# Token routing with raw logits kept expert by token, inverse roots turned in their place, and pooling of raw tokens that are centred in the experts' stage

## The edit

- Raw logits: the gate is now the stationary operand (64 columns) and 512 tokens stream, one half of the tokens into PSUM partitions 0 to 63 and the other into 64 to 127. These eight matmuls come behind all the turns of the tokens. ScalarE copies them to `raw`.
- VectorE copies each token's inverse root over 64 experts (`each`); TensorE turns these to expert by token, and VectorE multiplies them with `raw` into `product`, to which ScalarE adds the bias.
- All eight chunks of the next image's channel statistics, and not only four, are now taken before the selection. `sq` is made after `low_lo`.
- GpSimd no longer normalizes the tokens. `selT` is written by VectorE (not ScalarE) as the turned selection times `each`, and pooling multiplies it (64 columns stationary) with raw tokens, each half into its own PSUM partitions. The two halves are copied, and one matmul with `pairs` adds and turns them.
- In `experts` one matmul with a matrix of 1/128 takes the channel mean of the pooled vectors, and it is subtracted.

The hunk with the names of semaphores is left out.

```diff
--- before.py
+++ after.py
...
@@ -369,10 +369,10 @@
             down = first.xg[:, 1:IMG + 1:2, 0:IMG:2]
             inside = slice(1, 1 + LOW)
             nc.vector.tensor_copy(first.low_hi[:, inside, inside], down).then_inc(sem("parts_ready"), 1)
-            nc.vector.tensor_tensor(first.sq[:, inside, inside], down, down, ALU.mult).then_inc(sem("squares_ready"), 1)
             dve.wait_ge(sem("parts_ready"), 1)
             nc.vector.tensor_tensor(first.low_lo[:, inside, inside], down, first.low_hi[:, inside, inside].bitcast(f32),
                                     ALU.subtract).then_inc(sem("parts_ready"), 1)
+            nc.vector.tensor_tensor(first.sq[:, inside, inside], down, down, ALU.mult).then_inc(sem("squares_ready"), 1)
 
         def shift_columns(act):
 
@@ -527,7 +527,10 @@
                 w = sbt("w2s", [P, NT])
                 y = sbt("y2", [P, NT])
                 t = sbt("t2", [P, NT])
-                scaledT = sbt("scaledT", [P, HT, 2, E])
+                each = sbt("each", [P, HT, 2, E])
+                raw = sbt("raw", [P, TOK // 2])
+                product = sbt("product", [P, TOK // 2])
+                halves = sbt("halves", [P, P])
                 logit = sbt("logit", [P, TOK // 2])
                 prob = sbt("prob", [P, TOK // 2])
                 rest = sbt("rest", [P, TOK // 2])
@@ -566,17 +569,17 @@
                                 j = 4 * g + r
                                 last = nc.tensor.transpose(ps[:, g % 4, r * P:(r + 1) * P], X[:, j * P:(j + 1) * P], ident[:])
                             last.then_inc(sem("ln_tr"), 1)
-                            for r in range(4):
-                                j = 4 * g + r
-                                last = nc.tensor.matmul(ps[:, 4 + j // 8, (j % 8) * E:(j % 8 + 1) * E], X[:, j * P:(j + 1) * P], wgT[:],
-                                                        start=True, stop=True)
-                            if g % 2:
-                                last.then_inc(sem("raw_logits"), 1)
+
+                        for k in range(4):
+                            for h in range(2):
+                                at = h * (TOK // 2) + k * BANK
+                                last = nc.tensor.matmul(ps[h * E:(h + 1) * E, 4 + k, :], wgT[:], X[:, at:at + BANK], start=True, stop=True)
+                            last.then_inc(sem("raw_logits"), 1)
 
                         for k in range(HT):
-                            if k % 8 == 0:
-                                pe.wait_ge(sem("tokens_scaled"), 2 + k // 8 * 2)
-                            last = nc.tensor.transpose(ps[:, k // 4, (k % 4) * P:(k % 4 + 1) * P], scaledT[:, k].rearrange("p h e -> p (h e)"), ident[:])
+                            if k % 4 == 0:
+                                pe.wait_ge(sem("roots_spread"), k // 4 + 1)
+                            last = nc.tensor.transpose(ps[:, k // 4, (k % 4) * P:(k % 4 + 1) * P], each[:, k].rearrange("p h e -> p (h e)"), ident[:])
                             if k % 4 == 3:
                                 last.then_inc(sem("logits_ready"), 1)
 
@@ -586,6 +589,7 @@
                         nc.tensor.transpose(ps[:, 5, 0:8], swapped[:], ident[0:8, 0:8]).then_inc(sem("best_back"), 1)
                         pe.wait_ge(sem("probs_ready"), 1)
                         nc.tensor.matmul(ps[:, 6, 0:1], pairs[:], zsum[:], start=True, stop=True).then_inc(sem("sums_paired"), 1)
+                        group_statistics(pe)
 
                         for k in range(HT):
                             if k % 4 == 0:
@@ -597,13 +601,13 @@
                         for k in range(HT):
                             if k % 4 == 0:
                                 pe.wait_ge(sem("kept_sel"), k // 4 + 1)
-                            pe.wait_ge(sem("tokens_normed"), HT + k + 1)
                             for h in range(2):
-                                last = nc.tensor.matmul(ps[:, 4, 0:E], tok[:, HT * h + k, :], selT[:, k, h, :],
-                                                        start=(k == 0 and h == 0), stop=(k == HT - 1 and h == 1))
-                            if k == 3:
-                                group_statistics(pe)
+                                last = nc.tensor.matmul(ps[h * E:(h + 1) * E, 4 + h, 0:P], selT[:, k, h, :], tok[:, HT * h + k, :],
+                                                        start=(k == 0), stop=(k == HT - 1))
                         last.then_inc(sem("pooled_done"), 1)
+
+                        pe.wait_ge(sem("halves_kept"), 2)
+                        nc.tensor.matmul(ps[:, 6, 0:E], halves[:], pairs[:, 0:E], start=True, stop=True).then_inc(sem("halves_joined"), 1)
 
                     @block.scalar
                     def _(act):
@@ -611,11 +615,15 @@
                             act.wait_ge(sem("ln_tr"), g + 1)
                             nc.scalar.activation(tok[:, 4 * g:4 * g + 4, :], ps[:, g % 4, :].rearrange("p (r n) -> p r n", n=P),
                                                  ACT.Copy).then_inc(sem("ln_raw"), 1)
+                        for k in range(4):
+                            act.wait_ge(sem("raw_logits"), k + 1)
+                            nc.scalar.activation(raw[:, k * BANK:(k + 1) * BANK], ps[:, 4 + k, :], ACT.Copy).then_inc(sem("raw_kept"), 1)
                         act.wait_ge(sem("ln_var"), 1)
                         nc.scalar.activation(y[:], w[:], ACT.Sqrt).then_inc(sem("ln_root"), 1)
                         for k in range(4):
-                            act.wait_ge(sem("logits_ready"), k + 1)
-                            nc.scalar.activation(logit[:, k * BANK:(k + 1) * BANK], ps[:, k, :], ACT.Identity, bias=bg[:]).then_inc(sem("logits_out"), 1)
+                            act.wait_ge(sem("logits_scaled"), k + 1)
+                            nc.scalar.activation(logit[:, k * BANK:(k + 1) * BANK], product[:, k * BANK:(k + 1) * BANK], ACT.Identity,
+                                                 bias=bg[:]).then_inc(sem("logits_out"), 1)
                         act.wait_ge(sem("spread_ready"), 1)
                         nc.scalar.activation(topp[:], top[:], ACT.Exp, bias=nmax[:])
                         nc.scalar.activation(prob[:], logit[:], ACT.Exp, bias=nmax[:], accum_out=zsum[:]).then_inc(sem("probs_ready"), 1)
@@ -624,22 +632,12 @@
                             act.wait_ge(sem("selected"), k + 2)
                             quarter = rest[:, k * BANK:(k + 1) * BANK]
                             nc.scalar.activation(quarter, quarter, ACT.Copy, scale=rz[:]).then_inc(sem("scaled"), 1)
-                        for k in range(4):
-                            act.wait_ge(sem("turned_sel"), k + 1)
-                            nc.scalar.activation(selT[:, 4 * k:4 * k + 4].rearrange("p r h e -> p r (h e)"),
-                                                 ps[:, k, :].rearrange("p (r n) -> p r n", n=P), ACT.Copy).then_inc(sem("kept_sel"), 1)
                         group_root(act)
                         shift_most(act)
 
                     @block.gpsimd
                     def _(pool):
                         clear_margins(pool)
-                        pool.wait_ge(sem("tokens_scaled"), 1)
-                        for k in range(HT):
-                            for h in range(2):
-                                j = HT * h + k
-                                nc.gpsimd.tensor_scalar(tok[:, j, :], tok[:, j, :], mv[:, j, 0:1], y[:, j:j + 1],
-                                                        ALU.subtract, ALU.mult).then_inc(sem("tokens_normed"), 1)
                         shift_rest(pool)
 
                     @block.vector
@@ -657,14 +655,18 @@
                         dve.wait_ge(sem("ln_root"), 1)
                         chain(nc.vector.reciprocal(y[:], y[:]))
                         newton_rsqrt(dve, chain, y[:], w[:], t[:])
-                        for c in (0, 2, 1, 3):
-                            dve.wait_ge(sem("raw_logits"), c + 1)
-                            each = y[:, 8 * c:8 * c + 8].rearrange("p (j o) -> p j o", o=1).broadcast_to([P, 8, E])
-                            nc.vector.tensor_tensor(scaledT[:, c % 2 * 8:c % 2 * 8 + 8, c // 2, :], ps[:, 4 + c, :].rearrange("p (j e) -> p j e", e=E),
-                                                    each, ALU.mult).then_inc(sem("tokens_scaled"), 1)
+                        root = y[:].rearrange("p (h j o) -> p j h o", h=2, o=1)
                         for k in range(4):
-                            dve.wait_ge(sem("logits_out"), k + 1)
-                            last = nc.vector.max(out=best[:, k, :], in_=logit[:, k * BANK:(k + 1) * BANK])
+                            nc.vector.tensor_copy(each[:, 4 * k:4 * k + 4], root[:, 4 * k:4 * k + 4].broadcast_to([P, 4, 2, E])).then_inc(sem("roots_spread"), 1)
+                        for k in range(5):
+                            if k < 4:
+                                dve.wait_ge(sem("logits_ready"), k + 1)
```

(28 more changed lines are left out.)

## What the kernel has to compute

```python
def _ln_t(v, eps=1e-5):                     # over the 128 channels of a token
    m = jnp.mean(v, axis=-1, keepdims=True)
    s = jnp.var(v, axis=-1, keepdims=True)
    return (v - m) / jnp.sqrt(s + eps)

def _L1_ffn_ref(x, gate_w, gate_b, weight1, weight2):   # x = _ln_t(t)
    B, S, D, E, H, O, K = (512, 2048, 128, 64, 512, 128, 8)
    logits = jnp.einsum('bsd,ed->bse', x, gate_w) + gate_b
    probs = jax.nn.softmax(logits, axis=1)               # over the tokens
    vals, idx = jax.lax.top_k(probs.transpose(0, 2, 1), K)   # 8 tokens of each expert
    ...
    gathered = jnp.take_along_axis(x, flat_idx[:, :, None], axis=1)
    pooled = jnp.einsum('bked,bke->bed', gathered, topv)
    h = gelu(pooled @ weight1 + bias1); out = h @ weight2 + bias2   # by expert (shortened)
    ...                                                  # outputs added back at the 8 tokens
t = t + _L1_ffn_ref(_ln_t(t), ...)
```

## Baseline

| what | before |
|---|---|
| time, median of 3 (lowest, highest) | 3362.17 us (3356.77, 3364.49) |
| the profiled execution: time, span | 3364.56 us, 3362.8 us |
| mean granted TensorE clock over the span | 0.942 |
| busy over the span: PE, DVE, ACT, POOL | 90%, 76%, 71%, 11% |
| first routing block: first work, last work, next stage's first work | 780.6, 839.1, 840.8 us |
| granted clock in its parts: 786 to 800, 812 to 820, 820 to 830, 830 to 841 us | 0.54, 0.54, 0.84, 0.50 |

### One profiled run, no edit

One profiled execution on the slowest core, in us unless ns is written; L12 is line 12 of the kernel. 1 busy time (PEld: TensorE's weight loads), 2 busy tenths in 40 slices (PEclk: granted clock), 3 DMA queues, 4 the chain that ended last, 5 costly groups with the idle time before them and its releaser, 6 DMA issues. The chain is left out here.

```text
span 3362.8 us, 60670 instructions
## 1 busy us (share of the span) xinstructions
PE 3020.6 (90%) x25743; PEld 1394.4 (41%) x25743; DVE 2564.2 (76%) x2530; ACT 2390.9 (71%) x2918; POOL 366.7 (11%) x475
## 2 busy tenths in 40 slices
PE   5789999996988999998778999999688999999769
PEld 4643333335744333334654333333573433333435
DVE  4847899896557889988584899899575789989723
ACT  3429999993417999996433999998441999999510
POOL 1000000004000000001400000000400000000320
PEclk9899999996988999999789999999798999999879
DMA  0004555552002545554000555555100346556388
GB/s 29 1 1 101 122 128 117 126 123 76 1 0 51 126 113 126 123 117 123 15 0 1 121 125 117 125 125 117 64 1 0 82 113 129 121 119 130 99 303 352
DMA packets 66434, 325.13 MB, mean 97 GB/s; under 512 B 15632, under 2 KB 16048, under 8 KB 34656
## 3 DMA queue, kind: packets, MB, share of 16 engines
q0 software_dynamic: 36608, 251.67, 33.7%
q1 hardware_dynamic: 28384, 60.97, 5.3%
q10 hardware_dynamic: 1152, 8.39, 0.6%
HBM read 64.69 MB, written 21.43 MB: 26 GB/s over the span
## 5 line engine op out<-in xcount | busy, mean ns | idle before, releaser
L1368 DVE TENSOR_TENSOR S<-S,ring 128x2048 f32<-128x2048 f32 x736 | 1686.5, 2291 | 207.9 <-ACT ring L1347 160.9
L1347 ACT ACTIVATE ring<-ps 128x1536 f32<-128x1536 f32 x1024 | 1483.4, 1449 | 0.0
L1280 PE MATMUL ps<-ring,V 128*32 128x512 f32 x8192 | 1085.5, 606 | 12.3 <-DVE inverse_over_qlo L1376 12.3
L1345 ACT ACTIVATE ring<-ps 128x512 f32<-128x512 f32 x1024 | 612.4, 598 | 69.5 <-PE ps L1269 67.4
L1269 PEld LDWEIGHTS ps<-qhi,khi 32*128 32x128 f32 x4096 | 197.5, 183 | 877.2 <-ACT ring L1345 815.0
L1269 PE MATMUL ps<-qhi,khi 32*128 32x512 f32 x4096 | 522.0, 499 | 20.6 <-ACT ring L1345 12.1
L1269 PE MATMUL ps<-qlo,khi 32*128 32x512 f32 x4096 | 417.0, 394 | 0.0
L1269 PE MATMUL ps<-qhi,klo 32*128 32x512 f32 x4096 | 415.2, 394 | 0.0
L1280 PEld LDWEIGHTS ps<-ring,V 128*32 128x32 f32 x8192 | 166.0, 108 | 400.0 <-issue 360.2
L1254 POOL DMA_DIRECT2D M<-ring x192 | 161.2, 839 | 1448.0 <-ACT ring L1347 786.9
L1269 PEld LDWEIGHTS ps<-qlo,khi 32*128 32x128 f32 x4096 | 201.4, 185 | 39.9
(11 more groups left out here) (284 smaller groups left out, 2508.9 us busy)
## 6 DMA issues: line engine op xcount, KB each, us to landing
M<-ring POOLq DMA_DIRECT2D x224, 1024.0 KB, 7.2
W<-in_L_ffn_weight_dram POOLq DMA_DIRECT2D x16, 1024.0 KB, 9.4
W<-in_L_ffn_weight_dram SPq DMA_DIRECT2D x16, 1024.0 KB, 13.4
X<-in_x_dram SPq DMA_DIRECT2D x20, 512.0 KB, 5.6
t_scratch<-X SPq DMA_DIRECT2D x4, 2048.0 KB, 8.5
inverse_over_qlo<-zi_scratch SPq DMA_DIRECT2D x112, 64.0 KB, 4.9
tin<-t_scratch SPq DMA_DIRECT2D x3, 2048.0 KB, 13.3
out_dram<-tin ACTq DMA_DIRECT2D x6, 1024.0 KB, 4.0
```

The costliest lines, as they stand in the source:

```text
L1280: last = nc.tensor.matmul(ps[h * D:(h + 1) * D, 7, :], V[:, kt, h * D:(h + 1) * D], PR[:, t % PBUFS, h * BANK:(h + 1) * BANK], start=(kt = ...
L1345: nc.scalar.activation(PR[:, t % PBUFS, 0:BANK], ps[:, 0, :], ACT.Exp, scale=SCALE1).then_inc(sem("exp_done"), 1)
L1347: nc.scalar.activation(PR[:, t % PBUFS, BANK:H * BANK], ps[:, s:s + 3, :].rearrange("p a n -> p (a n)"), ACT.Exp, scale=SCALE1).then_inc(s ...
L1368: nc.vector.tensor_tensor(dst, dst, PR[:, t % PBUFS, :], ALU.add).then_inc(sem("tile_added"), 1)
```

## On the chip

Run time went down by 1.1%.

The changed kernel took 3329.35 us (median of 4 runs, 3325.91 to 3332.13) against 3363.12 us for the kernel before: a ratio of 0.9894, 95% interval 0.9877 to 0.991, so about 1.1% faster. The time lies in the forecast range (3324 to 3359), 12 us under the forecast of 3341. The profiled executions have spans of 3329.2 and 3362.8 us, 33.6 us apart.

The account below looks back on a forecast made before the run. The routing block's first part was taken as bound by TensorE at half clock; 6 us saved in front of each of four blocks, 24 us in all, less a little for the next stage's clock, gave 3341 us, range 3324 to 3359.

Parts of the forecast that it names:

- The front: Routing block's first part, bound by TensorE at half clock: without gate matmuls between turns, the block saves 6 us there.
- roots "6.5 us earlier": Routing block's front: inverse roots ready near 798 instead of 804.5 on the first block's timeline.
- gate matmuls 6.9 us at half clock: Behind the turns: new gate matmuls run as four overlapping pairs, 6.9 us, ending at 794.4.
- the two column groups overlap: New gate matmuls: the two token halves were expected to run side by side, 1.72 us a matmul at half clock.
- 18.7 us after the roots instead of 14.1: Roots to selection: VectorE gains about 1.2 us of copies and products and 3.4 us of statistics moved ahead.
- 16.5 us forecast, 20.6 before: Selection start to block end: GpSimd's normalization goes, and ScalarE's shifts end the block after 16.5 us.
- Roots to last work: Rest of the routing block after the roots: claimed to stay at about 35 us.
- 3 us for the clock at the next stage: After the routing blocks: a little taken off the 24 us gain for TensorE's clock.
- The added matmul in the experts' stage: Experts' stage: the extra matmul was expected to hide behind the weights' loading.
- The way to a loss that I had named: Gate matmuls (13.7 us) and pooling (over 13) serial at half clock: about 4 us a block lost, 3378 us; slower 0.07.

## Looking back

### Why the range held, and which steps of the prediction missed

**The main cause.** The time was gained in the four routing blocks, whose lengths sum to 219.2 us before and 185.7 after, and most of it because TensorE no longer does its gate matmuls between the turns of the tokens, for which the token statistics wait. Before, VectorE's statistics (0.87 us a group) waited for each group of four turns, 2.45 us apart at the lower clock and 1.28 at the full one, as the second block of the kernel before shows:

```profile
1577.18 0.87 DVE L651 BATCH_NORM_STATS2 st<-tok 128x6 f32<-128x128 f32 x4 [3.11 <-ACT tok L612]
1579.64 0.87 DVE L651 BATCH_NORM_STATS2 st<-tok 128x6 f32<-128x128 f32 x4 [1.58 <-ACT tok L612]
...
1585.97 0.87 DVE L651 BATCH_NORM_STATS2 st<-tok 128x6 f32<-128x128 f32 x4 [0.56 <-ACT tok L612]
...
1587.25 0.87 DVE L651 BATCH_NORM_STATS2 st<-tok 128x6 f32<-128x128 f32 x4 [0.41 <-ACT tok L612]
```

They ended 15.3 us after a block's start (19.8 in the first), and the inverse roots came at 19.3 (23.9). Behind unbroken turns they end at 8.4 to 8.5, and the roots come at 13.1 to 13.5. With only the order of the gate matmuls changed, one added line in the kernel before, it took 3340.49 us against 3363.95, a gain of 23.5 us where the whole change gained 33.8; the blocks' sum fell by 30.9 us, and the roots came at 12.5. The new form of the logits is not what made it faster.

The clock also rises sooner behind unbroken turns (figures in the last section), but the order counts without that. In the changed kernel the copies of the turned groups came 0.85 us apart while the clock still stood at 0.50, as fast as VectorE can take them:

```profile
780.86 0.60 ACT L616 ACTIVATE tok<-ps 128x512 f32<-128x512 f32 x1 [0.26 <-PE ps L570]
...
781.72 0.60 ACT L616 ACTIVATE tok<-ps 128x512 f32<-128x512 f32 x1 [0.26 <-PE ps L570]
```

**Why earlier roots shorten the whole block.** Before, the block's end hung on GpSimd: it started normalizing the tokens with the roots, 31 us of work, and then made its shifts. Last work stands 34.4 us after the roots in the second block of the kernel before (53.7 - 19.3), 34.6 when only the new logits are put into it, 34.5 when only the order is changed. Whatever the selection did meanwhile, the end moved with the roots. In the changed kernel GpSimd's work is gone, and the end follows the roots through the selection: 17.8 us to its start and 15.4 from there.

**The front: roots "6.5 us earlier", gate matmuls 6.9 us at half clock.** The mechanism was right and the sizes were off. Turns alone took 6.1 us, and the clock stood at 1.00 by the time the gate matmuls began, so these took 3.65 us. That the two column groups overlap was right: with the halves one after the other they took 5.42 us, and the kernel 3339.63 us, 10 us more. The Trainium skill ("TensorE: Matmul & The Clock Gate", Part 3: Packing small matmuls) says that matmuls at distinct column positions run concurrently. The trace agrees for two groups of 64 columns: 16 records of 592 ns in 3.65 us. The roots are 10.6 us earlier in the first block and 5.8 to 6.2 in the others; I had said 6.5 for all.

**One block was read for four.** The prediction's rows came from the first block, where the clock rose only 18 us after the start, though TensorE was busy throughout; in the others it rose after 8.4 to 8.7 us (near 1584.1 in the second block, which starts at 1575.4). When the old front (gate matmuls between the turns, scaled logits turned) was put back into the changed kernel, the clock rose after 8.5 us in the first block as well. So some 4.8 of the 33.6 us between the two traces (58.5 against 53.7) is one late rise, which the same front did not show in that other trace. What delayed it, and whether the unprofiled executions of the kernel before have it too, no run shows. That my 6.5 us came close in the other three blocks is an accident: too slow a new front was set against too slow an old one.

**From roots to selection: "18.7 us after the roots instead of 14.1".** It became 17.5 to 17.8. The channel statistics moved ahead of it cost 3.0 us there and not 3.4, and root copies and products some 0.5 us and not 1.2 (with the new logits alone the stretch grew from 14.1 to 14.3 us to 14.8): a copy over 512 columns took 0.36 us, and the products interleave with the search for the top 8. On balance moving the statistics is free within the uncertainty: with half of them put back behind the selection the ratio to the kernel before was 0.9895, against 0.9894 for the changed kernel.

**From selection to the end: 16.5 us forecast, 20.6 before.** It became 15.4 to 15.5. ScalarE's shifts end the block as forecast. The removal of GpSimd's work is worth little by itself, since the selection's chain stands close behind: with the old front and the rest of the change the kernel took 3356.01 us against 3363.95, and a block ended 1.7 us earlier. Roots to last work was forecast to stay; it fell from 34.4 to 33.2 us (46.4 - 13.2), some 5 us in all four blocks. This, and not the front, is the larger part of the 12 us by which the forecast was too high: the roots, 28.6 us earlier in sum and not 26, account for 2.6 us.

**The rest of the sum.** I took off 3 us for the clock at the next stage. Outside the blocks nothing changed (3143.6 and 3143.5 us). The added matmul in the experts' stage cost nothing that shows. The way to a loss that I had named, the two halves of the gate matmuls and pooling running serially, 4 us more a block, did not come: pooling took 3.71 us and ended 6.7 us before the block did.

**What was missed in kind** is the attribution. I wrote that the gate matmuls left the groups, but priced their new shape as part of the gain. The old shape behind the turns, tried with the rest of the change kept, gives roots 0.8 us earlier and a selection 2.7 us earlier (28.3 against 31.0), as ScalarE has no raw logits to copy ahead of the root, and VectorE no copies of the roots and no product to make. It shortens each block by another 2.6 us (175.3 against 185.7 in sum), though the whole time, 3327.24 us at a ratio of 0.9881 (0.9865 to 0.9898) against 0.9894, differs by less than the measurement's uncertainty. The stages outside were 6 us longer in that trace, and TensorE stood at the lower clock there for 254 us in place of 237. Why the clock stayed low longer is open.

### What to carry to other kernels

When one engine feeds another through a queue in program order, put first what the other engine waits for, and fill in the independent work behind it; test that by order alone before changing the form of the work. Find which chain ends a stage in several repetitions of it, not in the first: here one slow engine's fixed 31 us tied the end to the moment at which it could start. Where two chains end within 2 us of each other, removing the longer is worth only the difference, until the start that both share moves as well.

### What the runs showed of the hardware

- The granted clock rose from 0.50 to 1.00 4.7 to 5.6 us after the start in every block that began with unbroken turns (24 blocks of six kernels). With 64-column gate matmuls mixed in it took 8.4 to 8.7 us in seven blocks and 18.4 in one, although TensorE, from its start at 780.6, was busy nearly all the time (windows of the kernel before, first block; columns: stretch, its length, busy us of PE, PEld, DVE, ACT and POOL, granted clock, DMA share, GB/s):

```profile
779.00:786.00 7.00, 5.37 (x27) 5.41 (x28) 2.00 (x9) 1.19 (x2) 3.15 (x4) 0.50 0.67 277
786.00:800.00 14.00, 13.83 (x71) 13.69 (x70) 4.81 (x23) 4.04 (x7) 0.00 (x0) 0.54 0.03 13
```

- Matmuls of a free column group start before older ones of a busy group: with four matmuls of the first half queued ahead of four of the second, 8 of 16 records ran in pairs (5.42 us in place of 7.0). The record that raises the second half's first semaphore started at 789.19, ahead of two first-half records at 789.56 and 789.99. The Trainium skill ("TensorE: Matmul & The Clock Gate", Part 3: Packing small matmuls) says that matmuls start and end strictly in order. The starts measured here don't fit that: a strict order leaves only the seam to overlap, 14 steps, 6.2 us. The ends as reported do fit: that semaphore rose only at 790.61, when the last record of the first half was done (789.99 + 0.59), and ScalarE's first copy started at 790.63.
- The gate products of 4096 tokens took 7.26 us with 128 stationary and 64 streamed columns (32 matmuls, 0.23 us each at the full clock), and 3.65 us with 64 stationary and 512 streamed columns in pairs. The pairs make the difference, not the swap of the operands: the same 16 records one by one, 0.43 us apart, would take 7.0 us. Behind the turns the slower one was hidden; the faster one held the roots up by 0.8 us, through ScalarE's four copies ahead of its load of the root's table.
